# Holding TensorE's up product for the silu of the unit just ahead, from unit 14 on

### Which function is being tuned?

```
xn = layernorm(x)
Q, K = elu(xn@Wq.T + bq) + 1, elu(xn@Wk.T + bk) + 1;  V = xn@Wv.T + bv
KV = K.T @ V per sequence;  attn = (Q @ KV / (Q . sum(K))) @ Wo.T + bo
combine = grouped top-4 of 16 experts by sigmoid(xn @ gate.T), weights normalised, x 2.5
moe = sum over e of combine[:, e] * (silu(xn @ expert_up[e]) @ expert_down[e])   # up 256x128, down 128x256
out = x + attn + moe + silu(xn @ shared_up) @ shared_down
```

### Which lines change?

From unit 14 on TensorE waits, before the up product of unit u, until `fs_done` is u and no longer until it is u-1. `fs_done` is raised by one with each silu, so the silu of unit u-1 must be done where before that of unit u-2 had to be. Units below 14 and all else stay.

```diff
                 if u < UNITS:
                     pe.wait_ge(fx_lo, u + 1)
                     pe.wait_ge(fw_ready, u + 1)
-                    wait(pe, fs_done, u - 1)
+                    if u >= FROM:
+                        pe.wait_ge(fs_done, u)
+                    else:
+                        wait(pe, fs_done, u - 1)
                     split3(X[u % 2][:, 0:UR],
```

### Where does the old version spend its time?

The page is one execution under the profiler, slowest core; times in us unless marked ns, Lnnn a source line. Parts: engine busy times, 40 slices in busy tenths (PEclk is TensorE's granted clock), DMA queues, the critical chain, the costliest instruction groups (busy, mean ns, idle before and its releaser), DMA issues.

```text
span 956.0 us, 19692 instructions
## 1 busy us (share of the span) xinstructions
PE 776.1 (81%) x5280; PEld 723.1 (76%) x5280; DVE 694.3 (73%) x2411; ACT 556.4 (58%) x1172; POOL 578.1 (60%) x581
## 2 busy tenths in 40 slices
PE   9999999999999999996476777676776777876762
PEld 8898989898898988886376777666776766766761
DVE  7988898888888898898365666655565665665662
ACT  6777777767677766662265555445454554554440
POOL 1167776666667776667455556555656556656554
PEclk9999999999999999998698798988798799787795
DMA  5334554455444333333397888788788878888692
GB/s 186 115 141 170 190 188 182 178 189 189 152 165 172 143 135 119 120 114 123 112 360 222 278 257 264 245 283 251 239 263 257 264 232 277 263 272 260 210 304 59
DMA packets 137564, 194.64 MB, mean 204 GB/s; under 512 B 16608, under 2 KB 113008, under 8 KB 137456
## 3 DMA queue, kind: packets, MB, share of 16 engines
q1 hardware_dynamic: 106640, 108.69, 38.4%
q0 software_dynamic: 28064, 81.93, 22.3%
q10 hardware_dynamic: 2752, 2.77, 1.0%
HBM read 104.19 MB, written 105.04 MB: 219 GB/s over the span
## 4 chain that ended last, share of the span: by engine, by line
PE 56%; DVE 12%; another core or an unknown queue 12%; issue 11%; ACT 4%; POOL 2%; SPq 1%; DMA 1%; ACTq 1%; DVEq 0%; POOLq 0%
PE bank_a L330 20%; PE bank_y L330 15%; PE bank_x L330 14%; PE bank_a L1627 4%; DVE xn L1141 2%; DVE xt_l L1354 1%; ACT xt_h L776 1%; PE bank_a L1452 1%; DVE xn L1372 1%; PE bank_y L1434 1%; POOL rows_by_expert L554 1%; DVE hs_l L1396 1%; ACT hs_h L819 1%; ACT k_l_p L788 1%
## 5 line engine op out<-in xcount | busy, mean ns | idle before, releaser
L554 POOL DMA_INDIRECT rows_by_expert<-xn,slots_now x192 | 197.7, 1030 | 120.1 <-PE bank_a L330 57.9
L1354 DVE TENSOR_TENSOR xt_l<-bank_a,xt_h 128x512 fp32r<-128x512 f32 x143 | 98.4, 688 | 126.1 <-ACT xt_h L776 113.3
L643 POOL DMA_INDIRECT rows_by_expert<-xn,f_id x128 | 123.1, 961 | 91.8 <-issue 29.0
L330 PE MATMUL bank_y<-we,hs_h 128*128 x572 | 137.9, 335 | 33.7 <-DVE xn L1372 8.4
L330 PEld LDWEIGHTS bank_y<-we,hs_h 128*128 128x128 f32 x572 | 102.3, 218 | 44.1 <-issue 43.2
L814 ACT ACTIVATE hid<-bank_x 128x256 f32<-128x256 f32 x143 | 55.4, 387 | 134.6 <-PE bank_x L330 71.4
L776 ACT CAST xt_h<-bank_a 128x512 fp32r<-128x512 f32 x143 | 83.8, 587 | 84.8 <-remote 56.5
L330 PE MATMUL bank_x<-xt_h,k_l_p 128*128 128x256 f32 x284 | 74.7, 323 | 54.6 <-DVE xt_l L1354 19.2
L330 PE MATMUL bank_x<-xt_h,k_h 128*128 128x256 f32 x288 | 74.7, 319 | 34.8 <-DVE xt_l L1354 21.4
L330 PEld LDWEIGHTS bank_x<-xt_h,k_l_p 128*128 128x128 f32 x284 | 57.9, 225 | 57.8 <-DVE xt_l L1354 35.0
L560 POOL DMA_INDIRECT rows_by_expert<-xn,slots_now x64 | 79.8, 1247 | 30.2 <-issue 13.8
(11 more groups left out here) (311 smaller groups left out, 2460.9 us busy)
## 6 DMA issues: line engine op xcount, KB each, us to landing
xn<-rows_by_expert SPq DMA_DIRECT2D x132, 272.0 KB
x_in<-rows_by_expert SPq DMA_DIRECT2D x80, 272.0 KB
rows_by_expert<-spare SPq DMA_DIRECT2D x22, 544.0 KB
out_dram<-rows_by_expert SPq DMA_DIRECT2D x16, 512.0 KB
x_in<-in_L_attn_x_dram SPq DMA_DIRECT2D x15, 512.0 KB
k_f<-rows_by_expert SPq DMA_DIRECT2D x16, 272.0 KB
q_f<-rows_by_expert SPq DMA_DIRECT2D x16, 272.0 KB
spare<-rows_by_expert SPq DMA_DIRECT2D x16, 272.0 KB
```

What stands on the lines that cost most here:

```text
L330: last = nc.tensor.matmul(dst, a, b, start=start and k == 0, stop=stop and k == n - 1, skip_group_check=mixed)
L554: G.indirect_dma_start(out=half_rows[:, :], in_=xn[:, c % NB, s, 0:RW], in_offset=None, out_offset=bass.IndirectOffsetOnAxis(ap=slots_now[ ...
L643: G.indirect_dma_start(out=half_rows[:, :], in_=f_y[u % YB][:, tile], in_offset=None, out_offset=offset).then_inc(added[u % CLS], 16)
L1354: V.tensor_tensor(f_l[u % 4], A[u % AB][:, :].rearrange("p (c s t) -> p c s t", c=KD, s=2), f_h[u % 4].bitcast(F32), ALU.subtract).then_in ...
```

### How long did it take before?

| what | value |
|---|---|
| median of 3 runs | 950.6 us (943.65 to 952.01) |
| the profiled execution | 957.69 us, its span 956.0 us |
| granted TensorE clock, mean | 0.911 of full |
| busy: PE, DVE, ACT, POOL | 81%, 73%, 58%, 60% |
| PE busy, tenths in 40 slices | 9999999999999999996476777676776777876762 |
| DMA busy, tenths in 40 slices | 5334554455444333333397888788788888878692 |
| chain that ended last | PE 56%; DVE 12%; another core or an unknown queue 12%; issue 11%; ACT 4% |

### Did it help?

Run time went up by 0.52%.

With the change the kernel takes 955.03 us (median of 20 runs, 949.92 to 957.93), and without it 950.11 us (20 runs, 943.27 to 956.37). The ratio is 1.0052, with an interval of 1.0030 to 1.0073: slower by half a per cent, and clear of the noise. The forecast was 962 us. Ratios here are taken from fast runs alone and need not equal the quotient of the medians beside them.

A forecast was written before the change was run, and what follows sets the result against it. The prediction took no engine as full in the units: TensorE, ScalarE and the transfers take turns. 16 us for stalls less some 4 us for transfers gave 950.6 + 12, about 962 us, range 940 to 984.

The forecast's parts named there:

- That TensorE ran ahead, and would stop to do so: Up product at 697.74 us starts before the preceding silu at 701.96; with the change it waits to about 702.4.
- That steady bursts lose nothing: In steady bursts an up product follows its predecessor after over 1.1 us and the silu takes 0.4, so nothing changes.
- That each stall costs TensorE 0.9 us: After a stall before a silu, TensorE's next up product starts at about 704.6 us, not 703.74: 0.9 us later.
- That 70 stalls cost a fifth to a third of 0.9 us each: About 70 silu stalls in the units' 500 us, a fifth to a third passed on: 70 x 0.9 x 0.25, 16 us.
- Less 4 us for transfers that run anyway: Some 4 us come off because longer gaps in TensorE's work coincide with transfers that are running anyway.
- The way to the other side, that later products make stalls shorter: Later products space out scatters and row loads, shortening 5 us stalls: about 935 us; faster by over 1% got 0.17.

### Why the forecast had the direction right and the size wrong

**The main cause of the outcome.** The change costs only 5 us (950.11 to 955.03, ratio 1.0052) because TensorE's lead over the silu was nearly all spare. The lead was large: TensorE began 68 of 128 up products ahead of the preceding silu's end, by 79.5 us in all, and with the change none; it then stood 76.2 us in 340 for silus. But ScalarE takes 1.57 us from one silu to the next for its own work, and in most cases a product that starts only when the silu ends is ready by then. In the trace after, up to unit 130, TensorE was held 39 times and the next silu was late nine times, by 4.0 us in all. Runs of a variant agree. In it ScalarE's queue issues the row loads, SyncE's queue has a few scalar operations more, and clock and transfer rate match the given kernel's. The same wait, added to it, cost 1 us (give or take 6) while TensorE stood 97.0 us in 340; some 50 us more of transposes cost it 7 us. What isn't separated is how much of the price the higher clock paid back (below).

**That TensorE ran ahead, and would stop to do so.** Right. The reading that an up product started while ScalarE still stood for 5.00 us before the preceding silu was confirmed by the new wait, which held TensorE 36 times in 340 us.

**That steady bursts lose nothing.** Right. Where ScalarE isn't late, up products start some 1.9 us apart, and one takes 0.9 us and its silu 0.4. In the trace after, 43 of the 45 holds stand behind a silu that was late itself.

**That each stall costs TensorE 0.9 us.** Too much, and the wrong engine to ask. The second up product behind a stalled silu started 2.47 us after that silu's start with the change and 2.08 before (medians of 37 and 29 stalls of over 1.5 us), so 0.4 us later, and 0.7 by the shortest of each. ScalarE does the silu and then three more operations, 1.58 us from silu to silu, before it wants the next product. TensorE, released at once, starts 0.53 us after the silu's start and has the product ready by then: in the stall looked at, the next silu came 1.58 us later, against 1.57 us in the trace before. Where the clock had fallen to 1.2 GHz at that point, the next silu waited 0.50 us.

**That 70 stalls cost a fifth to a third of 0.9 us each.** This term, 70 x 0.9 x 0.25, so 16 us, is the step that failed. The 70 are too many: they come from 49 waits in 340 us carried to 500 us, but units 14 to 142 take 413 us, which makes some 60, and not each wait stood behind a lead: TensorE was held 45 times. And each cost less: 4.0 us of later silus for 39 holds are 0.1 us apiece, against 0.22 in the forecast. The 5 us that were measured are 8% of 70 x 0.9. The forecast had no row for the share that it took as passed on; it reasoned that ScalarE stalls again soon and TensorE catches up, and did not ask when ScalarE would want the product. The added transposes give a share of a seventh, 14%, with an interval from about 6 to 22%, or a quarter if only the rise of TensorE's busy time is counted, 28.7 us. So a quarter isn't refuted as the share of TensorE's time in general; it is as that of these delays.

**Less 4 us for transfers that run anyway.** Not supported as put, and not tested in the given kernel. In a kernel with a few scalar operations more in SyncE's queue, 31% fewer bytes in each unit took the rate down from 249 to 174 GB/s, and the time did not fall.

**The way to the other side, that later products make stalls shorter.** Not seen. ScalarE's waits from 560 to 900 us came to 162 us before and 160 us after, summed over all its operations, with 5.4 us the longest before and 4.8 us after. They moved from the cast of rows (46.0 us behind signals that came late, 6.9 after) to the silu, and no time was won.

**The clock.** TensorE's time at 1.2 GHz from 450 us on fell from 165.6 us in the trace before to 116.3 in that after, and its busy time by 20 us. This refund wasn't in the forecast. The trace after had the highest mean clock of its 20 runs (0.938; the others 0.921 to 0.933), so a usual run got less back. What it is worth can only be estimated: at the quarter of TensorE's busy time that showed in the runs with added transposes, some 5 us (2 to 8), as much as the price itself. Without it the price would be some 10 us by this estimate, less than the forecast's 12 but no longer by half. No run held the clock fixed, so this stays open.

**What sets the pace instead** is only partly settled. Four ANDs and two semaphore steps more per unit in SyncE's queue cost 26 us (975.25 us), and handing half of its transfers to ScalarE's queue took 14 us of that off again (959.73 us). 56 us more of GpSimd's work, or 31% fewer bytes, moved nothing in that same kernel, where SyncE waited for only 6 us in 360. So SyncE's queue is at least one part of the pace there. In the given kernel SyncE waits 32 us in 360, and 71 with the change, so it isn't full; what else belongs to the loop (a load of partial sums, its down product, its scatter, and the load that waits for that scatter) was not taken apart. Nor was it tried what GpSimd's work costs outside of the kernel with the full SyncE queue. That the later silus are the 5 us of the end is a reading of the trace; no run shows the path to the end.

### What carries over to other kernels?

A lead of one engine over another is worth something only if the follower wants the result sooner than the leader could make it once released. Compare the two distances after a stall, here 0.53 us and a product of 0.95 us against ScalarE's 1.58 us step, before multiplying stalls by a delay. Where no engine is full, measure the share that is passed on by adding harmless work to one engine at a time, look what the clock did meanwhile, and include the queues that only issue transfers; on a kernel altered for the test, look first whether its waits are still those of the original.

### What did the runs show of the hardware that was not expected?

**TensorE's results are seen late around GpSimd's scatters.** Part of the timeline with the change (start us, duration us, what); two further silus start at 641.38 and 646.29:

```profile
642.27 0.28 PE L330 MATMUL bank_x<-xt_h,k_l_p 128*128 128x256 f32 x1
...
643.04 0.96 POOL L643 DMA_INDIRECT rows_by_expert<-xn,f_id  x1 [0.30 <-issue]
...
644.02 0.28 PE L330 MATMUL bank_y<-we,hs_l 128*128 x1
...
644.30 0.96 POOL L643 DMA_INDIRECT rows_by_expert<-xn,f_id  x1 [0.30 <-issue]
```

TensorE's records run from 642.27 to 644.30, but ScalarE and VectorE, both of which wait for them, go on only at 646.29 and 646.22, with "remote" as the releaser. Of the 37 stalls over 1.5 us before a silu in units 15 to 127 after the change, over half (21) ended between 0.99 and 1.05 us after the end of the last scatter of a row of scatters, and half (19) lasted 3.1 us; before the change the median was 1.12 us. Whether the matmuls themselves are late (their ends are modelled) or only their signals, the trace doesn't tell, and no run separated it.

**SyncE's queue is slower while GpSimd scatters.** In the trace before, units 14 to 128, the mean distance between the starts of two of SyncE's instructions is 0.20 us while GpSimd is not scattering, 0.26 us in the first microsecond of a row of scatters, 0.54 in the third and 0.74 in the fifth. With the extra scalar operations in SyncE's queue it is 0.13, 0.22, 0.37 and 0.56. With the change it rises to 0.6 us in the third microsecond and no further. SyncE's waits for scatters are not the whole of it: of its register moves in the trace before, which wait for nothing and mostly take 0.03 us, 20 of 70 took over 0.3 us (up to 0.73) from the third microsecond of a row on, and 7 of 89 outside of the rows. So a row of scatters seems to have a price for the queue that issues the next loads, beyond GpSimd's own time; why, the traces don't tell, and no run separated it from the transfers that run meanwhile.

**Small operations in an issuing queue can be dear.** Four ANDs and two semaphore steps per unit in SyncE's queue cost 26 us, 0.2 us for each of the 132 units whose partial sums it loads, with 21 us of it between the silus of units 14 and 142 in the traces (413.4 to 434.8 us). In that kernel 56 us more of GpSimd's work cost nothing that could be seen, and 50 us more of TensorE's about 5.
